# Attention weights turned by DMA transposes from SBUF to SBUF

### What does this kernel compute?

```python
# B, T, D = 8, 512, 256; 16 heads of 64, 64 random features
h = layernorm(x) * (1 + ca) + sa
q, k, v = h @ Wq, h @ Wk, h @ Wv
qp, kp = softmax_kernel(q, P, True), softmax_kernel(k, P, False)
k_cumsum = kp.sum(axis=-2)
D_inv = 1.0 / einsum('bhnm,bhm->bhn', qp, k_cumsum)
ctx = einsum('bhnm,bhne->bhme', kp, v)
out = einsum('bhme,bhnm,bhn->bhne', ctx, qp, D_inv)
x = x + ga * (out @ Wo + bo)
h = layernorm(x) * (1 + cb) + sb
x = x + gb * ffn(h)          # two experts: relu(h@wi + lora) @ wo, weighted
```

### What was edited?

The transposes on TensorE and the copies on ScalarE are taken out, and SyncE issues two DMA transposes for each pair, one for the high and one for the low half, from `w2` straight into `attw`. Two semaphores, one for each buffer of `w2`, count their landing; TensorE waits on them ahead of the attention output, and ScalarE ahead of writing a buffer of `w2` again. SyncE's other loads and stores of the iterations stand between the transposes in the same queue. The loop of SyncE over the iterations is unrolled.

```diff
-        s_wt = sem("weights_tr")
-        s_w = sem("attw_ready")
+        s_w = [sem(f"attw_turned{k}") for k in range(2)]
@@ sync
+            def turn(m, p):
+                sp.wait_ge(s_wl, m + 1)
+                for part in range(2):
+                    sp.dma_start_transpose(attw[:, part, p, :].rearrange("p (j t) -> p j t", t=P), w2[p % 2][:, part, :]).then_inc(s_w[p % 2], 16)
+
+            sp.wait_ge(s_kl, 3 * B)
+            for p in range(PR - 3):
+                turn(p, p)
...
             load_att(0, first=True)
             load_gate(0, first=True)
+            turn(PR - 3, PR - 3)
+            for s in (0, 1):
+                turn(8 + s - 2, PR + s - 2)
+            sp.wait_ge(s_y, 2)
+            turn(8, 0)
+            turn(9, 1)
             load_att(1)
-            with sp.Fori(2, B) as i:
+            for s in range(4, PR):
+                turn(8 + s - 2, s - 2)
+            for i in range(2, B):
+                for s in (0, 1):
+                    turn(8 * i + s - 2, PR + s - 2)
+                sp.wait_ge(s_y, 2 * i)
+                turn(8 * i, 0)
+                turn(8 * i + 1, 1)
                 load_att(i)
+                turn(8 * i + 2, 2)
+                turn(8 * i + 3, 3)
                 store(i - 2)
                 load_gate(i - 1)
+                for s in range(6, PR):
+                    turn(8 * i + s - 2, s - 2)
+            for s in (0, 1):
+                turn(8 * B + s - 2, PR + s - 2)
@@ tensor
-            def weight_transposes(m, p, first):
-                pe.wait_ge(s_wl, m + 1)
-                if not first:
-                    pe.wait_ge(s_w, m)
-                for part in range(2):
-                    for j in range(TC):
-                        op = pe.transpose(tr16[:, part, j * P:(j + 1) * P], w2[p % 2][:, part, j * P:(j + 1) * P], ident16[:, :])
-                op.then_inc(s_wt, 1)
@@ tensor, attention_out
-                    pe.wait_ge(s_w, 8 * i - 1) if pairs.stop < PR else pe.wait_ge(s_w, 8 * i)
+                    pe.wait_ge(s_w[0], 128 * i)
+                    pe.wait_ge(s_w[1], 128 * i if pairs.start else 128 * i - 32)
@@ scalar
-            def weights_hi(m, p, early):
+            def weights_hi(m, p, early, turned):
                 act.wait_ge(s_wf, m + 1)
                 if not early:
-                    act.wait_ge(s_wt, m - 1)
+                    act.wait_ge(s_w[p % 2], 32 * turned)
                 act.activation(w2[p % 2][:, HI, :], qk[p % 2], ACT.Copy).then_inc(s_wh, 1)
-            def weights_copy(m, p):
-                act.wait_ge(s_wt, m + 1)
-                act.activation(attw[:, :, p, :], tr16, ACT.Copy).then_inc(s_w, 1)
```

More of the change, by code:

```diff
@@ L181, in build @@
         bank = [ctx.enter_context(nc.psum_tensor(f"bank{i}", [P, 512], F32)) for i in range(8)]
-        tr16 = bank[3][:, :].bitcast(F16).rearrange("p (s t) -> p s t", s=2)
         s_small = sem("small_loaded")
@@ L309, in ffn_units @@
             return at + [[]] * (3 - len(at))
-        def finished(s):
-            return () if s == 2 else (3, 2) if s == 3 else (2,)
         def late_weight(k):
@@ L803, in iteration @@
                     units = ffn_units(s, wrap, late)
-                    ready = [lag for lag in finished(s) if live(s, lag, att, wrap)]
                     if att and s == 0:
@@ L814, in iteration @@
                         attention_out(i, 0, range(PR - 1), att)
-                    if s == 1 and ready:
-                        weight_transposes(m - 2, (s - 2) % PR, False)
                     for back, u in units[0]:
                         unit(i + 1 - back, u, att, late)
-                    if len(ready) == 2:
-                        weight_transposes(m - 3, 0, not wrap)
                     if att and s > 1:
@@ L835, in iteration @@
                         ffn_out(i, 0)
-                    if ready and s != 1:
-                        weight_transposes(m - 2, (s - 2) % PR, False)
                     if late and s == 0:
@@ L1027, in iteration @@
                     if live(s, 2, att, wrap):
-                        weights_hi(m - 2, (s - 2) % PR, early=not wrap and s < 4)
+                        weights_hi(m - 2, (s - 2) % PR, early=not wrap and s < 4, turned=4 * i + s // 2 - 1)
                     if att and s == 4:
@@ L1036, in iteration @@
                         h_copy(B + i - 1, 1, h2, bank[H2_BANKS[1]])
[L1037 to L1041, removed]
                     if att and s not in UNITS and s != 4:
@@ L1052, in iteration @@
                         unit(i + 1 - back, u, spare=not att and back == 1)
-                    if ready and s != 1:
-                        weights_copy(m - 2, (s - 2) % PR)
                     for back, u in units[2]:
```

### What does the profiler show before the change?

How to read it: one execution, slowest core, us unless ns; L and a number is a source line. 1 busy time by engine, 2 the same in 40 slices (tenths; PEclk the granted TensorE clock), 3 DMA queues, 4 the chain that set the end, 5 groups by cost and what they waited for, 6 DMA issues and landing times.

```text
span 1099.8 us, 20909 instructions
## 1 busy us (share of the span) xinstructions
PE 868.6 (79%) x7688; PEld 585.5 (53%) x7688; DVE 715.3 (65%) x1497; ACT 571.8 (52%) x936; POOL 546.4 (50%) x465
## 2 busy tenths in 40 slices
PE   5538585859585859598798898898888988988777
PEld 4315444445353535366557657567476575575544
DVE  4867373637364644456877977878769777787534
ACT  3716353535353444555475584674755746737522
POOL 4715252525252523644556465575564664754613
PEclk9868797979797979799899999999999999999889
DMA  8200000000000000001000000000000001000000
GB/s 266 103 0 21 1 20 1 19 0 19 0 19 0 0 1 1 1 1 36 30 1 1 30 25 16 37 0 29 24 0 29 24 4 48 0 29 24 1 24 20
DMA packets 10684, 24.86 MB, mean 23 GB/s; under 512 B 2034, under 2 KB 5114, under 8 KB 10642
## 3 DMA queue, kind: packets, MB, share of 16 engines
q1 hardware_dynamic: 10642, 24.29, 6.6%
HBM read 20.07 MB, written 4.22 MB: 22 GB/s over the span
## 4 chain that ended last, share of the span: by engine, by line
issue 32%; DVE 20%; PE 17%; POOL 16%; ACT 11%; DMA 1%; SPq 1%; POOLq 0%; DVEq 0%; ACTq 0%
POOL kexp L402 5%; POOL sq L402 4%; PE bank L571 4%; DVE work L1325 3%; PE bank L536 3%; POOL work L465 3%; DVE qsum L1328 2%; ACT wk_s L979 2%; ACT bank L984 2%; ACT proj L899 2%; DVE wk_s L1368 2%; POOL x_in L483 2%; DVE sq L1117 2%; ACT sq_f L902 2%; PE bank L772 1%
## 5 line engine op out<-in xcount | busy, mean ns | idle before, releaser
L402 POOL TENSOR_TENSOR sq<-sq_f,sq 128x512 f16<-128x512 f32 x128 | 160.9, 1259 | 222.5 <-DVE sq L1117 164.4
L1113 DVE SCALAR_TENSOR_TENSOR proj<-bank,proj 128x512 f16<-128x512 f32 x128 | 87.8, 686 | 68.2 <-ACT sq_f L902 67.3
L555 PE MATMUL bank<-head_half,sq 128*128 128x2 f16 x1024 | 44.6, 164 | 101.4 <-POOL sq L402 92.0
L545 PE MATMUL bank<-pfeat,proj 128*128 128x128 f16 x1536 | 114.5, 228 | 11.8 <-DVE proj L1113 11.8
L899 ACT ACTIVATE proj<-bank 128x512 f16<-128x512 f32 x128 | 75.5, 590 | 82.9 <-PE bank L536 82.7
L402 POOL TENSOR_TENSOR w<-work,w 128x512 f16<-128x512 f32 x64 | 77.7, 1214 | 80.5 <-ACT w L995 80.5
L536 PE MATMUL bank<-hT,wk_s 128*128 (+1 forms) x384 | 105.1, 416 | 8.2 <-POOL hT L402 6.4
L545 PEld LDWEIGHTS bank<-pfeat,proj 128*128 128x128 f16 x1536 | 98.5, 102 | 21.1 <-issue 6.7
L571 PE MATMUL bank<-kexp,xhat 128*128 128x512 f16 x384 | 95.7, 403 | 14.4 <-POOL kexp L402 13.8
L555 PEld LDWEIGHTS bank<-head_half,sq 128*128 128x128 f16 x1024 | 40.3, 97 | 125.3 <-POOL sq L402 101.8
L1121 DVE TENSOR_REDUCE mx<-bank 128x8 f32<-128x512 f32 x128 | 87.2, 681 | 21.6 <-PE bank L545 21.4
(11 more groups left out here) (159 smaller groups left out, 1689.0 us busy)
## 6 DMA issues: line engine op xcount, KB each, us to landing
x_in<-in_L_attn_x SPq DMA_DIRECT2D x16, 512.0 KB, 3.2
out_x<-xhat SPq DMA_DIRECT2D x8, 512.0 KB
row_a<-rows_scratch SPq DMA_DIRECT2D x8, 256.0 KB, 3.5
scores<-in_wmod SPq DMA_DIRECT2D x1, 1536.0 KB, 6.9
featT<-in_L_attn_Wk SPq DMA_DIRECT2D x1, 1024.0 KB, 9.2
kexp<-in_L_attn_Wq SPq DMA_DIRECT2D x1, 1024.0 KB, 10.1
kexp<-in_wi_t SPq DMA_DIRECT2D x1, 1024.0 KB, 12.0
featT<-in_wo_t SPq DMA_DIRECT2D x1, 1024.0 KB, 6.4
```

The lines of the kernel that those rows point to most:

```text
L402: return pool.tensor_tensor(out, value, hi, ALU.subtract)
L545: op = pe.matmul(bank[banks[1][p % 2]][:, j * P:(j + 1) * P], proj[p % 2][:, st, j * P:(j + 1) * P], pfeat[:, mv, :], start=(a == 0), stop ...
L1113: dve.scalar_tensor_tensor(out=proj[p % 2][:, LO, :], in0=bank[banks[0][p % 2]][:, :], scalar=1.0 / W_UP, in1=proj[p % 2][:, HI, :], op0=A ...
```

### What were the times without the change?

| | us |
|---|---|
| median of three runs | 1103.47 (1096.42 to 1103.67) |
| span of the profiled execution | 1099.8 |
| TensorE busy | 868.6 (79%) |
| VectorE busy | 715.3 (65%) |
| ScalarE busy | 571.8 (52%) |
| GpSimd busy | 546.4 (50%) |
| DMA queue of SyncE, share of 16 engines | 6.6% |

### What was expected?

No single engine was taken to bound the 73.6 us iteration, TensorE being nearest; 4 to 6 us gained less 2 to 3 us of latency, net 2 to 3 over seven iterations, took 14 to 21 us off 1103.5: 1088 us, range 1045 to 1225.

### Faster or slower?

New time over old: 1.0072, so slower.

The kernel after the change takes 1108.99 us (median of nine runs, 1105.38 to 1114.32), against 1103.47 before; the ratio is 1.0072, 95% interval 1.0048 to 1.0097. So it is a little slower, by about 0.7%, where 1.4% faster had been forecast. The profiled execution took 1108.99 us with a span of 1107.2.

What follows compares the result with a forecast made beforehand.

Steps and rivals of the forecast that it cites:

- A transfer's price: SyncE queue: no row priced a transposing transfer; plain issues took 0.33 us, a plain 128 KB load landed in 3.6 us.
- The turn-round: Attention stage, from a pair's ready low half to its use: about 4.5 us instead of 2.
- throughput: Two-deep weight buffers: a pair's two transfers must fit a 9.2 us step; up to 4.6 us each costs nothing.
- The gain ahead of new waits: Attention stage: removed TensorE transposes, ScalarE copies and TensorE waits for weights gain 4 to 6 us an iteration.
- The price of the new latency: Attention stage, where pair 7 has no slack: waiting for transfers gives back 2 to 3 us an iteration, some hidden.
- The sum: Whole kernel: net 2 to 3 us over seven full iterations, 14 to 21 us off 1103.5, giving 1088 us.
- The rival named: SyncE queue: sixteen transfers of about 6 us make 96 us against 73.6, ending about 1270; slower by over 1%: 0.38.

### Why was the prediction wrong?

The main cause of the measured outcome: only the work of pairs 6 and 7, which the attention output needs at once, lay on the path, and for just these pairs the change puts waits in its place that are longer and that let TensorE's clock fall. With the transposes and copies of pairs 0 to 5 alone left out of the kernel before, its time did not change (ratio 0.9998, 0.9976 to 1.0020); with those of pairs 6 and 7 alone left out it fell to 0.9775. With all transposes left out and none put in their place it was 0.9753. The DMA transposes take all of that back and 0.7% more (1.0072). With 20 filler matmuls into an unused bank in TensorE's wait for pair 7, which keep its clock up, the ratio was 0.9895.

- **A transfer's price.** The prediction had no row for it; it took 4.5 us from the ready low half of a pair to the landing of both halves, instead of 2 us before, and held queueing at 6 us each for the danger. An issue took 1.2 us and each half landed 2.5 us after its issue began, so pair 6 was there 3.75 us after its low half (813.06 to 816.81 us), and TensorE began on pair 7 3.85 us after its low half, against 2.83 before. The turn-round itself was priced high enough, and throughput never was a bound.
- **The gain ahead of new waits, 4 to 6 us an iteration.** Too large; this step failed. It was read from busy time: 4.9 us of TensorE and 3.3 us of its waits. With no transposes at all the whole kernel gained 24.3 us, about 3 us for each of its eight iterations. The gaps at the transposes of pairs 0 to 5 were waits on the chain through GpSimd, VectorE and ScalarE; with the transposes gone TensorE came to the next instruction sooner and waited there. With the DMA transposes its waits for GpSimd's squares grew from 3.4 to 13.1 us over five iterations; with pairs 0 to 5 alone left out, at an unchanged time, they were 13.9 us. The feed-forward part of an iteration (from its first matmul with `wi` to the matmuls that spread the key sums, `k_rows`) even went from 27.1 to 28.1 us.
- **The price of the new latency, 2 to 3 us an iteration, some of it hidden.** Too small; this step failed too, and it is the larger miss: over seven iterations 14 to 21 us had been set for it, and the transfers cost some 35 us (ratio 1.0072 against 0.9753). The latency of pair 7 was not what was too small. TensorE's wait for it grew by 1.4 us, from 1.12 to 2.48. Two terms were put at nothing. The first is the clock: after these idle 2.5 us TensorE was granted a mean clock of 0.66, and 27 matmuls took 4.78 us instead of 3.12, so 1.6 us more. With the fillers in the wait the same 27 took 3.11 us at clock 1.00, and the kernel 1092.6 us. The Trainium skill, page "TensorE: Matmul & The Clock Gate", section "HAM oscillation — how this bites in real kernels", describes DMA waits between groups of matmuls that let the clock fall, so that each group starts slow; this trace agrees behind pair 7's wait in four of the five middle iterations, and in the other one behind pair 6's (21 matmuls in 4.13 us instead of 2.46). The second is pair 6: its transfers hold up the output's start by 1.0 to 1.8 us in three of these five, where nothing had waited for it before.
- **The sum.** Predicted 4 to 6 less 2 to 3 was put at 2 to 3 us gained an iteration. Measured, as means of the five middle iterations, which add up where medians do not: 73.96 us before, 71.58 with no transposes at all, 75.59 with the transfers. So 2.4 us were gained: 1.29 ahead of the attention output, 1.64 in it and 0.44 behind it, less 1.01 that the feed-forward part grew. And 4.0 were given back: 3.69 in the output, 0.94 ahead of it (pair 6), less 0.64 behind it. That is a loss of 1.6 us. The five iterations do not hold all: of the 23 us between the profiled executions before and with no transposes, 12 lie in them and 7 ahead of them. The time of 1108.99 us lies inside the range of 1045 to 1225 but on the other side of before.
- **The rival named,** transfers of 6 us each that queue up and end at 1270 us, did not come. The slower side came by latency and by the clock behind it, which the prediction had priced as a part of the gain or not at all.

That order counts, and not only the transfers' number, was shown by sending each high half off before the low half was ready: the same 128 transfers, 1092.98 us, ratio 0.9899.

What stays open: with pair 7 alone back on TensorE the time was 1101.4 us, 8 us under the change and not 14 to 20. The wait for pair 6 explains part of it; why two of its iterations took over 75 us was not tried. Nor is it settled why the feed-forward part grows by 0.9 us. It does so with no transfers at all too (28.0 us in the median), so the DMA is not needed for it; with pairs 0 to 5 alone left out it was 27.1 us in three of the five iterations and 28.0 and 28.1 in two, so their removal alone does not decide it either. In the kernel before and with pairs 6 and 7 alone left out it was 27.1 us in all five. The rows at the end of this document bear on it.

### What carries over to other kernels?

Price removed work by the place of its result's first reader: in this kernel the results that wait a step for their reader gave back nothing, and those read at once gave back nearly all. Moving the step to an engine with a longer latency then costs little for the early results and much for the last ones, which here were the only ones that could pay. Where a new wait of some us is put before TensorE, count the matmuls behind it at a lower clock as well (here 4.78 instead of 3.12 us), and split a transfer so that only its last part follows the last producer.

### What did the runs show of the hardware?

- A DMA transpose from SBUF to SBUF of 128x512 float16 took 1.2 us of SyncE's queue to issue, two to four times what plain loads took (0.33 us before, 0.58 and 0.43 after), and landed 2.5 us after its issue began. In all, the queue had 80274 packets against 10642, and its share of the 16 DMA engines rose from 6.6 to 15.1%.
- Matmuls that ran while transfers moved 100 GB/s kept their speed: 20 fillers in 2.35 us at clock 1.00, as 21 of the output's in 2.46 with no transfers beside them. The Trainium skill, page "SBUF — State Buffer", section "SBUF: two separate sides", says that a DMA cannot slow a compute operation; this trace agrees.
- The clock does not fall after every such wait: in one iteration after the change the idle time was 2.50 us and the 27 matmuls behind it still took 3.11 us:

```profile
974.61 3.11 PE L801 MATMUL bank<-featT,scores 128*128 128x256 f16 x27 [2.50 <-issue]
```

- In the feed-forward part VectorE and GpSimd can delay each other, and where they start within 10 ns either may be the one. Before, GpSimd was the one delayed (1.71 us instead of 1.16); after, in two of the five iterations, it was VectorE (1.69 us instead of 0.68), and ScalarE waited for it. Timeline rows before:

```profile
793.07 0.68 DVE L1325 SCALAR_TENSOR_TENSOR work<-qexp,work 128x512 f32<-128x512 f32 x1
...
793.07 1.71 POOL L402 TENSOR_TENSOR kexp<-wk_s,kexp 128x512 f16<-128x512 f32 x1
```

and after:

```profile
795.98 1.69 DVE L1319 SCALAR_TENSOR_TENSOR work<-qexp,work 128x512 f32<-128x512 f32 x1
...
795.97 1.15 POOL L422 TENSOR_TENSOR kexp<-wk_s,kexp 128x512 f16<-128x512 f32 x1
```

The Trainium skill, page "SBUF — State Buffer", section "SBUF: two separate sides", tells of a port pair that VectorE and GpSimd share as an exclusive lock, taken by whichever starts first. The rows after the change agree: GpSimd starts at 795.97 us and keeps its 1.15 us, VectorE starts at 795.98 and takes 1.0 us longer. In the rows before both start at 793.07 as printed, so which was first can't be read. With no transposes at all the feed-forward part took 28.01 to 29.46 us in the four iterations with such a long VectorE row, and 27.13 us in the one without. In the middle iterations of all runs no part of 27.1 us has one. So such a row goes with 0.9 us more or above; but others grew without it (28.1 to 28.3 us after the change), and what decides which engine comes first was not tried.
